# Four conditional layers on one core: inputs laid out on the host, logits first, a low-part matmul three matmuls later

### Which function is being tuned?

```python
# layer 0: two of 8 skills per row of the batch (softmax of cond, top 2) and a shared MLP; inner size 512
g = x @ gate_w; u = x @ up_w
mlp = (gelu(g) * u) @ down_w
x = x + sum_e(w_e * mlp_e(x)) + mlp_shared(x)
# layer 1: one of 8 experts (argmax of cond), hidden size 256
up = x @ wu.T + bu; gate = x @ wg.T + bg
x = x + (silu(up) * gate) @ wd.T + bd
# layer 2: weights mixed by cond
x = x + x @ sum_g(y_g * weight_g * mask).T + bias
# layer 3: a base matrix and a LoRA term per expert, rank 16
x = x + x @ W_base.T + b_base + 2 * lora(x, As, Bs, cond)
```

### Which lines change?

The host lays out all inputs: x arrives as feature by token, layer 1's and 3's weights and biases transposed and joined in one array each, the skill weights joined. On the chip `turn_x`, `turn_w`, `move_x` and `move_w` are gone (32 transposes of 128x128 for x, 52 for weights and biases); x is loaded straight to `xT`, layer 1 straight to `l1_w`, and the routing's small tiles move from `l1_w` to `arena`. The logits are the first issue of SyncE, not of GpSimd. The gate weights are rounded on VectorE, the exponential moves ahead of ScalarE's first rounding of x. The third matmul of shared down (`hid_lo`) is issued behind the up matmuls and not ahead of them, and GpSimd waits for it before it writes `hid_lo` again.

```diff
             def load_x(t):
-                sp.dma_start(x_tok[:, GR * t:GR * (t + 1), :],
-                             x_rows[t * BANK:(t + 1) * BANK].rearrange("(g p) d -> p g d", p=P)).then_inc(x_loaded[t], 16)
+                cols = slice(t * BANK, (t + 1) * BANK)
+                sp.dma_start(xT[:, cols], x_dram[:, cols]).then_inc(x_loaded[t], 16)
+
+            sp.dma_start(logits[:], cond).then_inc(cond_loaded, 16)
             load_x(0)
...
-            pool.dma_start(logits[:], cond).then_inc(cond_loaded, 16)
...
-            def split_hidden(s, j):
+            def split_hidden(s, j, first=False):
                 pool.wait_ge(hid_rounded, s + 1)
+                if not first:
+                    pool.wait_ge(dn_done, 2 * s - 2)
...
-                act.wait_ge(turned, t + 1)
-                nc.scalar.activation(x_hi[:, j, :], ps[:, M_BANK + j, :], ACT.Copy).then_inc(x_rounded, 1)
...
-            act.wait_ge(gate_loaded, 16)
-            nc.scalar.activation(shared_hi[:, 0:I], raw_shared[:, 0:I], ACT.Copy).then_inc(gate_rounded, 1)
+                act.wait_ge(x_loaded[t], 16)
+                nc.scalar.activation(x_hi[:, j, :], xT[:, bass.ds(t * BANK, BANK)], ACT.Copy).then_inc(x_rounded, 1)
+
+            act.wait_ge(gap_ready, 1)
+            nc.scalar.activation(expd, diff, ACT.Exp).then_inc(gap_exp, 1)
             round_x(0, 0)
...
             gate = slice(0, I)
+            dve.wait_ge(gate_loaded, 16)
+            V.tensor_copy(shared_hi[:, gate], raw_shared[:, gate]).then_inc(gate_rounded, 1)
...
-                pe.wait_ge(hid_split, s + 1)
-                T.matmul(y, shared_dn_hi[:, w], hid_lo[:, c % 2, :], start=False, stop=c == C0 - 1).then_inc(dn_done, 2)
+
+            def down_shared_lo(t, j, c):
+                pe.wait_ge(hid_split, t * C0 + c + 1)
+                T.matmul(ps[:, Y_BANK + j, :], shared_dn_hi[:, bass.ts(c, D)], hid_lo[:, c % 2, :], start=False,
+                         stop=c == C0 - 1).then_inc(dn_done, 2)
...
-                    down_shared(t, j, c - 2)
+                    earlier = (t, j, c - 2)
                 else:
-                    down_shared(t - 1, 1 - j, c + C0 - 2)
+                    earlier = (t - 1, 1 - j, c + C0 - 2)
+                down_shared(*earlier)
                 gate_or_up(ps[:, G_BANK + 2 * (c % 2) + 1, :], I + c * P, j)
+                down_shared_lo(*earlier)
...
-            warm(Y_BANK, 2)
-            turn_x(0, 0, x_loaded[0])
-            warm(Y_BANK, 3)
+            warm(Y_BANK, 8)
             first_units()
...
-            turn_w(0)
             for c in range(C0):
                 unit_shared(SH_T - 1, 1, c)
-                for n in range(2 * c + 1, 2 * c + 3):
-                    turn_w(n)
```

More of the change, by code:

```diff
@@ L16, with cond_resid_kernel @@
 FLT_MAX = 3.4028234663852886e38
[L19 to L40, removed]
+def cond_resid_kernel(nc, x_dram, cond, sk_gu, sk_dn, sh_gate, sh_up, sh_dn, l1_dram, l2_dram, l3_dram, b_base, out):
+    B, S, D = out.shape
     E = cond.shape[1]
-    I = sk_gate.shape[2]
-    H1 = w_up.shape[1]
-    R = lora_a.shape[1]
+    I = sh_gate.shape[1]
+    C1 = (l1_dram.shape[2] - 1) // (3 * P + 2)
+    H1 = C1 * P
+    R = P // E
     SCALING = 32.0 / R
@@ L61, in cond_resid_kernel @@
     C0 = I // P
-    C1 = H1 // P
     GU, DN = 2 * I, C0 * D
@@ L87, in cond_resid_kernel @@
     assert C0 == 4 and U_H % 4 == 0 and U_K % 4 == 2 and T_H % 2 == 0 and T_K % 2 == 1 and T_L1 % 2 == 1
-    x_rows = x.rearrange("b s d -> (b s) d")
     out_rows = out.rearrange("b s d -> (b s) d")
@@ L114, in staged @@
             return v
[L116 to L132, removed]
+        l2_parts = staged(PARTS * E // 2 * D).bitcast(BF16).rearrange("p (i g t) -> p i g t", i=PARTS, g=E)
+        half_x = [staged(TC) for _ in range(4)]
+        raw_l2_mask = staged(E * D + D)
+        raw_l2 = raw_l2_mask[:, 0:E * D].rearrange("p (g t) -> p g t", g=E)
+        raw_mask = raw_l2_mask[:, E * D:]
         QK, QL = NF * BK + NH * BT, NT * BT
@@ L171, in cond_resid_kernel @@
         slot_x_hi, slot_x_lo = ([v[:, 0, bass.ts(j, KC)] for j in range(2)] for v in (x_hi, x_lo))
-        l3_t = sb("l3_t", [P, 3, P])
+        l3_all = sb("l3_all", [P, 3 * P + 1])
+        l3_t = l3_all[:, 0:3 * P].rearrange("p (n c) -> p n c", n=3)
+        l2_bias = l3_all[:, 3 * P:]
         a_hi, a_lo = sb("a_hi", [P, P], F32R), sb("a_lo", [P, P], F32R)
-        bias_t = sb("bias_t", [P, NBIAS])
         bias3 = sb("bias3", [P, D])
@@ L209, in cond_resid_kernel @@
         x2_cols = sb("x2_cols", [1, B], I32)
[L212 to L218, removed]
+        temp = staged
         ones, before = temp(P), temp(P)
@@ L274, in cond_resid_kernel @@
         masked_loaded = sem("masked_loaded")
-        turned = sem("turned")
         x_rounded = sem("x_rounded")
-        moved_act = sem("moved_act")
         x_split = sem("x_split")
@@ L318, in cond_resid_kernel @@
         out_stored = sem("out_stored")
-        N_W = 1 + E + E // 2
-        assert N_W == 1 + 2 * C0 + 4
         def load_regs(eng, ap, most):
@@ L360, in load_x @@
             def load_x(t):
-                sp.dma_start(x_tok[:, GR * t:GR * (t + 1), :],
-                             x_rows[t * BANK:(t + 1) * BANK].rearrange("(g p) d -> p g d", p=P)).then_inc(x_loaded[t], 16)
+                cols = slice(t * BANK, (t + 1) * BANK)
+                sp.dma_start(xT[:, cols], x_dram[:, cols]).then_inc(x_loaded[t], 16)
+            sp.dma_start(logits[:], cond).then_inc(cond_loaded, 16)
             load_x(0)
             sp.dma_start(raw_shared[:, I:GU], sh_up).then_inc(up_loaded, 16)
-            sp.dma_start(raw_shared_dn.rearrange("p (c h) -> p c h", c=C0),
-                         sh_down.rearrange("(c p) h -> p c h", p=P)).then_inc(down_loaded, 16)
+            sp.dma_start(raw_shared_dn, sh_dn).then_inc(down_loaded, 16)
@@ L368, in _ @@
             for t in range(1, SH_T):
                 load_x(t)
[L370 to L383, removed]
@@ L384, in _ @@
-            sp.dma_start(raw_l3[:, 2, :].rearrange("p (e r) -> p e r", e=E),
-                         lora_b.rearrange("e o r -> o e r")).then_inc(small_loaded, 16)
+            sp.dma_start(raw_l2_mask, l2_dram).then_inc(l2_loaded, 16)
+            sp.dma_start(skill_gu[:], sk_gu).then_inc(skills_loaded, 16)
+            sp.dma_start(skill_dn, sk_dn).then_inc(skills_loaded, 16)
+            sp.dma_start(l3_all[:], l3_dram).then_inc(small_loaded, 16)
             sp.dma_start(bias3[:], b_base.rearrange("(a d) -> a d", a=1).to_broadcast([P, D])).then_inc(small_loaded, 16)
-            sp.dma_start(skill_gu[:, :, I:GU], sk_up.rearrange("e h i -> h e i")).then_inc(skills_loaded, 16)
@@ L388, in _ @@
-            sp.dma_start(skill_dn, sk_down.rearrange("e (c p) h -> p (e c) h", p=P)).then_inc(skills_loaded, 16)
-            sp.wait_ge(turned, SH_H)
-            sp.dma_start(raw_down, w_down.rearrange("e d h -> d e h")).then_inc(l1_loaded, 16)
+            sp.dma_start(l1_w[:], l1_dram).then_inc(l1_loaded, 16)
             rows = PARTS * E
@@ L450, in _ @@
             iota(dummy[:, QK:], [[0, NT], [1, BT]], base=B).then_inc(consts_made, 1)
-            with pool.Fori(0, (SH_T - 1) * C0 // 2) as i:
+            for s in range(2):
+                split_hidden(s, s, first=True)
+            with pool.Fori(1, (SH_T - 1) * C0 // 2) as i:
                 for j in range(2):
@@ L493, in _ @@
             pool.wait_ge(pads_cleared, 2)
-            pool.wait_ge(turned, SH_T)
             for c in range(C0):
@@ L548, in round_x @@
             def round_x(t, j):
-                act.wait_ge(turned, t + 1)
-                nc.scalar.activation(x_hi[:, j, :], ps[:, M_BANK + j, :], ACT.Copy).then_inc(x_rounded, 1)
-            def move_x(t, j):
-                act.wait_ge(x_split, t + 1)
-                nc.scalar.activation(xT[:, bass.ds(t * BANK, BANK)], ps[:, M_BANK + j, :], ACT.Copy).then_inc(moved_act, 1)
-            act.wait_ge(gate_loaded, 16)
-            nc.scalar.activation(shared_hi[:, 0:I], raw_shared[:, 0:I], ACT.Copy).then_inc(gate_rounded, 1)
+                act.wait_ge(x_loaded[t], 16)
+                nc.scalar.activation(x_hi[:, j, :], xT[:, bass.ds(t * BANK, BANK)], ACT.Copy).then_inc(x_rounded, 1)
+            act.wait_ge(gap_ready, 1)
+            nc.scalar.activation(expd, diff, ACT.Exp).then_inc(gap_exp, 1)
             round_x(0, 0)
@@ L563, in _ @@
             nc.scalar.activation(shared_hi[:, I:GU], raw_shared[:, I:GU], ACT.Copy).then_inc(up_rounded, 1)
-            act.wait_ge(gap_ready, 1)
             act.wait_ge(ident_made, 1)
-            nc.scalar.activation(expd, diff, ACT.Exp).then_inc(gap_exp, 1)
             nc.scalar.activation(table_scratch[:], ident[:, 0:1], ACT.Gelu_apprx_tanh)
@@ L573, in gelu_shared, with tile_shared @@
                                      ACT.Gelu_apprx_tanh).then_inc(act_done, 2)
-            def tile_shared(t, j, first=False):
+            def tile_shared(t, j):
                 for c in range(C0):
```

(107 more changed lines are left out.)

### Where does the old version spend its time?

The page is one execution under the profiler, slowest core; times in us unless marked ns, Lnnn a source line. Parts: engine busy times, 40 slices in busy tenths (PEclk is TensorE's granted clock), DMA queues, the critical chain, the costliest instruction groups (busy, mean ns, idle before and its releaser), DMA issues.

```text
span 368.9 us, 10680 instructions
## 1 busy us (share of the span) xinstructions
PE 350.9 (95%) x2646; PEld 317.5 (86%) x2646; DVE 286.2 (78%) x824; ACT 232.0 (63%) x545; POOL 201.8 (55%) x567
## 2 busy tenths in 40 slices
PE   4999789999999999999999999999979999999996
PEld 3667558778999999999999999999969999997884
DVE  3899997776668888888888888888837989883443
ACT  3533123346776777777777777776667888855540
POOL 6445355667514777777777777774355550017600
PEclk9999999999999999999999999999989999999999
DMA  8999900003000000000000000002820000000223
GB/s 228 347 281 302 273 5 2 0 3 75 17 0 3 2 0 0 2 0 0 0 0 0 0 0 0 0 0 51 163 46 3 0 0 0 0 0 22 68 59 87
DMA packets 20614, 18.78 MB, mean 51 GB/s; under 512 B 4862, under 2 KB 16167, under 8 KB 20519
## 3 DMA queue, kind: packets, MB, share of 16 engines
q1 hardware_dynamic: 20416, 18.24, 18.2%
q10 hardware_dynamic: 144, 0.26, 0.3%
q0 software_dynamic: 32, 0.00, 0.0%
HBM read 15.59 MB, written 2.92 MB: 50 GB/s over the span
## 4 chain that ended last, share of the span: by engine, by line
PE 74%; issue 15%; POOL 8%; POOLq 1%; DVE 1%; ACT 0%; DVEq 0%
PE ps L1383 15%; PE ps L1330 9%; PE ps L1373 8%; PE ps L1374 8%; PE ps L1375 8%; POOL hid_lo L441 5%; PE ps L1337 4%; PE ps L1353 3%; PE ps L1424 2%; PE ps L1523 2%; PE ps L1520 2%; PE ps L1480 2%; PE ps L1364 2%; POOL late L516 1%; PE ps L1239 1%
## 5 line engine op out<-in xcount | busy, mean ns | idle before, releaser
L1383 PE MATMUL ps<-hid_buf,slot_down 128*128 128x256 f32 x256 | 75.8, 379 | 0.0
L994 DVE TENSOR_TENSOR hid_buf<-ps,act_buf 128x256 f32<-128x256 f32 x142 | 56.3, 413 | 25.1 <-ACT act_buf L638 23.6
L441 POOL TENSOR_TENSOR hid_lo<-hid_buf,hid_hi 128x512 fp32r<-128x512 f32 x32 | 45.3, 1414 | 38.6 <-DVE hid_hi L914 38.6
L638 ACT ACTIVATE act_buf<-ps 128x256 f32<-128x256 f32 x142 | 50.6, 377 | 13.5 <-PE ps L1375 7.7
L1373 PE MATMUL ps<-x_hi,slot_hi 128*128 128x256 f32 x128 | 47.5, 371 | 0.4 <-DVE slot_lo L988 0.4
L1373 PE MATMUL ps<-x_hi,shared_hi 128*128 128x256 f32 x128 | 47.8, 374 | 0.0
L1330 PE MATMUL ps<-late,slots 128*128 (+1 forms) x304 | 42.9, 286 | 3.0 <-POOL late L516 2.7
L1016 DVE SCALAR_TENSOR_TENSOR x<-ps,w_skill,x 128x32 f32 x256 | 45.4, 235 | 0.4 <-PE ps L1383 0.4
L458 POOL COPY slot_x<-arena 128x32 f32 x196 | 45.2, 277 | 0.0
L468 POOL TENSOR_TENSOR x_lo<-slot_x,x_hi 128x256 fp32r<-128x256 f32 x32 | 23.8, 745 | 37.4 <-ACT x_hi L611 37.4
L572 ACT ACTIVATE act_buf<-ps 128x512 f32<-128x512 f32 x32 | 19.1, 597 | 35.5 <-PE ps L1249 34.9
(11 more groups left out here) (222 smaller groups left out, 906.7 us busy)
## 6 DMA issues: line engine op xcount, KB each, us to landing
skill_gu<-masked_weight SPq DMA_DIRECT2D x3, 768.0 KB
arena<-in_x_dram SPq DMA_DIRECT2D x8, 256.0 KB, 5.5
skill_gu<-n_L_cond_skill_gate_dram SPq DMA_DIRECT2D x1, 2048.0 KB, 9.9
skill_gu<-in_L_cond_skill_up_dram SPq DMA_DIRECT2D x1, 2048.0 KB, 11.4
out_dram<-l_w SPq DMA_DIRECT2D x8, 256.0 KB, 2.3
arena<-in_L_cond_W_down_dram SPq DMA_DIRECT2D x1, 1024.0 KB, 16.4
masked_weight<-arena SPq DMA_DIRECT2D x1, 768.0 KB, 5.0
arena<-in_L_cond_weight_dram SPq DMA_DIRECT2D x1, 512.0 KB, 10.6
```

The source lines that it names most:

```text
L441: nc.gpsimd.tensor_tensor(hid_lo[:, j, :], wide_hid[:, j, :], hid_hi[:, j, :].bitcast(F32), ALU.subtract).then_inc(hid_split, 1)
L638: nc.scalar.activation(act_buf[:, q, :], ps[:, G_BANK + q, 0:UNIT], ACT.Gelu_apprx_tanh).then_inc(act_done, 1)
L994: V.tensor_tensor(hid_buf[:, q, :], ps[:, G_BANK + q, UNIT:2 * UNIT], act_buf[:, q, :], ALU.mult).then_inc(hid_ready, 1)
L1383: T.matmul(ps[:, Y_BANK + 1 - j, 0:KC], slot_dn[j][:, bass.ts(c, D)], hid_buf[:, c, :], start=c == 0, stop=c == C0 - 1).then_inc(dn_done, 1)
```

### How fast was the old version?

| what | value |
|---|---|
| median of 3 runs | 369.97 us |
| the profiled execution, its time | 370.71 us |
| the profiled execution, its span | 368.9 us |
| TensorE busy | 350.9 us (95%) |
| VectorE busy | 286.2 us (78%) |
| ScalarE busy | 232.0 us (63%) |
| GpSimd busy | 201.8 us (55%) |
| granted TensorE clock, mean | 0.995 |
| DMA | 18.78 MB in 20,614 packets |
| TensorE waits for `hid_lo` (line 1276) | 3.7 us in 7 waits |
| first gelu of the shared MLP starts | 10.46 us |

### Did it help?

The kernel now needs 3.0% less time.

The kernel after takes 358.85 us, the median of 4 runs (358.82 to 359.0), against 370.43 us of before beside it (median of 4): a ratio of 0.9699, 95% interval 0.9653 to 0.9744. The profiled span goes from 368.9 to 357.2 us, 11.7 us less.

The account below looks back on a forecast made before the run. The prediction took VectorE as nearly full to about 52 us, with TensorE's transposes on the path behind that. Its terms, 5.9 + 1.2 + 1.3 + 1.3 = 9.7 us saved, gave 360.3 us, range 356.5 to 363.5 us.

Parts of the forecast that it names:

- the 52 transposes of the weights: Shared stage behind about 52 us: removing them from TensorE was to save 5.9 us, all on the path.
- The start: Kernel start: logits issued first land about 1.7 us earlier, VectorE gets 0.4 us of rounding; 1.3 us saved.
- Its work stays, so I count only about half of its idle: Shared stage to about 52 us: VectorE limits, so four x tiles and hidden waits save 1.3 of 2.55 us idle.
- The way to the other side: Shared stage: slower VectorE and GpSimd operations, 0.3 us in each of 32 units, give about 370 us; slower by over 1%: 0.02.
- what the low-part matmul's move was worth: Shared stage: 3.7 us of waits hidden, mostly where VectorE limits; shares 1.3 us with the four early x tiles.
- the sums for the late transposes: Shared stage behind 52 us: weights' transposes were to save 5.9 us and three x tiles 1.2 us.
- three tiles of x: Shared stage behind 52 us: three tiles no longer transposed on TensorE, 0.4 us each, save 1.2 us.
- the other stages are as they were: Stages outside the shared stage and the start, layer 1 among them: no change in time expected.

### Why was the prediction right in its total and wrong in several of its steps?

It gave 360.3 us (356.5 to 363.5), and 358.85 us was measured. The main cause is the one it named: TensorE is the limit behind some 52 us, and the 52 transposes of the weights there were its own time. Put back alone, with no copy behind them, they bring the kernel from 358.85 to 363.56 us, 4.7 us. The traces put 4.6 us of the gain between the first matmul of unit 27 (of the 32 units of the shared stage) and the full skill tiles, where these transposes stood; the prediction had 5.9, taken from the 0.44 us that four of them take in the chain. The term was 1.3 us too large.

**The start: right in kind, and under-sized.** The prediction had the logits 1.7 us earlier, less 0.4 us of new rounding, 1.3 us. They were used at 3.55 us instead of 5.88 (2.3 us), and VectorE's first product of the shared stage came 1.7 us earlier. With the logits back on GpSimd's queue the kernel takes 361.38 us, 2.5 us more: VectorE is nearly full until some 51 us, so a late start stays late.

**Wrong: "Its work stays, so I count only about half of its idle".** In the stretch where VectorE also does the routing the prediction expected 1.3 us from fewer transposes and hidden waits. From VectorE's first product to that of unit 14 it is 37.9 us before and 38.5 us after. VectorE's idle time did fall, from 2.5 to 1.5 us, which is about what was counted on. But the same 85 operations took 37.0 us instead of 35.4, and that ate it. Until the first matmul of unit 16 the gain is 1.8 us, where the start and this term together had 2.6. That VectorE sets the pace there was right: six tiles of x transposed again cost 1.6 us, of which the three early ones 0.1 us. But its work is no fixed sum. An operation that falls on a GpSimd pass can last until the pass ends: a TENSOR_TENSOR of eight columns took 1.17 us and ended within 0.03 us of the pass. Cutting GpSimd's passes to 32 columns (a part of the computation left out) made that stretch 30.7 us, with the same 85 operations in 27.6 us, and the kernel 350.8 us. The change moved the collisions. Three of the fourteen roundings of the product took 0.80 to 0.84 us after and one did before, where most take 0.43 us. Such stretched operations stood in the trace of before, three CASTs of 128x8 at 1.28 us each, where another form takes 0.17 us:

```profile
L803 DVE CAST l_w<-l_w 128x8 f32<-128x8 bf16 x3 | 3.8, 1275 | 0.1
```

I read VectorE's busy time without asking what filled it. The way to the other side that the prediction named, operations slowed by reading x from SBUF, is in part the same effect. GpSimd's fourteen passes took 19.4 us after and 18.2 before, 0.1 us in each unit and not the 0.3 that would have eaten the gain.

**Wrong: what the low-part matmul's move was worth.** The prediction counted its waits (3.7 us) mostly as covered by VectorE and gave them a share of 1.3 us. With the matmul put back in its old place in the kernel after, the time is 362.87 us, 4.0 us more. Unit 16 starts only 1.0 us late there (at 52 us), the full skill tiles 3.9 us. The trace of before shows little of this: behind 52 us its waits at that matmul have one row of 0.5 us, and the distances between the matmuls' starts show 1.0 us lost there in two units. Take the transposes away without the move, and the path over VectorE and GpSimd becomes the limit of the units. TensorE then waits for `hid_lo` 12 times, 6.2 us, and behind 52 us it loses 2.9 us ahead of that matmul. So the sums for the late transposes, which I took as independent of the move, hold only with it. In the kernel before, the move alone is worth 2.3 us (1.1 to 3.5). Between the first matmuls of units 16 and 27 the traces show 2.7 us where the prediction had 1.2 us for three tiles of x; the 1.0 us of waits that did stand there went too, and about 0.5 us stays unexplained.

**Missed: layer 1, 2.5 us in the profiled pair.** The prediction said "the other stages are as they were". TensorE has one gap there, for the load of layer 2's masked weights. It was 2.7 us before (the profile names GpSimd's gather) and 1.7 us after. Delaying that load in the kernel after made it 5.4 us and the kernel 363.8 us, so the load ends it, whichever engine the row names. The 1.0 us between the two is the load's own time. The first of its four transfers is issued 8.8 us ahead of layer 1's first matmul in both (255.2 and 264.0 us, 246.1 and 254.9 us), but its last packet ended 18.3 us behind that issue before and 17.3 us after, with packets of 2.54 and 2.42 us on the mean. The other 1.5 us are the clock: in the profiled run of before the granted clock fell behind the gap; after, it did not. This share is not a steady effect of the change: of 13 runs of before in one group, the six with a mean granted clock of 1.0 took 369.1 to 369.5 us and the seven with 0.993 to 0.995 took 370.0 to 371.8. Against the former the kernel after gains 10.4 us, not the 11.7 of the profiled pair. Why the load got shorter stays open. The kernel after and its five variants with that load unchanged had gaps of 1.6 to 1.9 us and loads of 17.2 to 17.5 us in their profiled runs, and before, with and without the low-part matmul moved, 2.7 and 18.3 us. So it is not TensorE's time for the transposes, the queue of the logits or the matmul's place; which part of the rest of the change it is no run separates. Nor is the kept clock sure behind the shorter gap: single runs of the variants lost it as well.

**The four undone parts do not add up.** 4.7, 1.6, 4.0 and 2.5 us are 12.8 us, more than the 9.1 us that the traces show up to the full skill tiles, and more than the whole 10.4 to 11.7: with one part back, the others have less slack.

**The total is closer than its terms.** By the profiled pair the prediction had 0.8 us too much before 52 us and 1.3 us too much for the weights' transposes, 1.5 us too little for units 16 to 27 and 2.5 us too little in layer 1. These errors are of opposite sign, and that it lies only 1.5 us off is in part luck.

### What carries over to other kernels?

Before you price work taken off the full engine, lay out the second path through a unit (here the up matmuls, VectorE, GpSimd, and back to TensorE): waits that the removed work covers are hardly in the old trace (here 1.0 us of the 2.9 that came up behind 52 us). A nearly full engine is not yet one with that much work; look for small operations with large times, and what another engine does while they run. When you pair events of two traces, take events whose place in the order of issue did not change. Where TensorE has to wait for a load in mid-kernel, look at the granted clock behind the wait too.

### What did the runs show of the hardware?

**VectorE and GpSimd hold each other up.** Routing operations of VectorE on 8 to 128 columns in SBUF took 1.17 to 1.32 us while GpSimd ran its two-input pass of 1.3 us, and 0.17 to 0.34 us with that pass cut short. It goes by form: VectorE's product of a PSUM and an SBUF input (line 829, 512 columns) took 0.69 us in every place, 676 to 692 ns before. GpSimd's pass stretches too, to 1.58 us where VectorE's subtraction of 512 columns with both inputs in SBUF had begun first. The change made that form: before, one input of this subtraction came from PSUM, and none of the first fourteen passes took over 1.40 us. Two lines of the kernel after, 0.25 us apart:

```profile
46.89 0.68 DVE L685 TENSOR_TENSOR x_lo<-arena,x_hi 128x512 fp32r<-128x512 f32 x1
47.49 1.28 DVE L805 TENSOR_SCALAR place_expert_l<-arena 128x38 fp32r<-128x38 f32 x1
```

```profile
47.14 1.58 POOL L399 TENSOR_TENSOR hid_lo<-hid_buf,hid_hi 128x512 fp32r<-128x512 f32 x1 [1.73 <-DVE hid_hi L832]
```

VectorE's subtraction ran to 47.57 us at its usual length, GpSimd's pass was long by 0.28 us, and the next VectorE operation ended with it (48.77 and 48.72 us). The Trainium skill, on the page "GPSIMD Engine Reference", section "1. Specifications", lists GpSimd's SBUF interfaces as shared with VectorE, with contention for VectorE instructions that have two SBUF inputs or run in a 2-port mode. These traces agree for the operations with two SBUF inputs, down to the product with a PSUM input that is left alone.

**The granted clock after a gap.** With TensorE waiting 1.7 us in layer 1 the clock stayed at the 2.4 GHz level in the profiled run of after; with 2.7 us before it was 0.50 in the window from 276 to 278 us, and with 5.4 us 0.50 from 265 to 269 us, ahead of the next matmul at 268.06 us even, and 0.65 in the next four. The level of 0.50 is the 1.2 GHz one. The window of before:

```profile
276.00:278.00 2.00, 2.00 (x13) 1.94 (x12) 0.62 (x3) 1.41 (x3) 1.07 (x8) 0.50 0.04 8
```

The Trainium skill, on the page "TensorE: Matmul & The Clock Gate", section "What's actually happening", describes the throttled clock as the default that activity releases; the fall behind a gap agrees with it. The other side is the variation: kernels whose profiled run kept the full clock had single runs at 0.993 to 0.995, most of them some 2 us longer (363.5 and 366.22 us, 362.8 and 364.53 us). The mean clock alone does not set that price: one run of before at 0.995 took 369.7 us, as another at 1.0 did, and with the logits back on GpSimd's queue a run at 0.994 took 361.38 us against 361.37 at 0.999. Where in those runs the clock fell no trace shows.
